# AdaLN feed-forward with a sign matrix on one core: a rebuilt head, with filler products between the turns of the sign blocks

### Which function is being tuned?

```python
def _cond(x, subjects, weights, bias):
    w, b = weights[subjects], bias[subjects]
    return jnp.einsum('bct,bcd->bdt', x, w) + b[:, :, None]

def _ffn(x, weight, gamma, beta, ln_weight, ln_bias):
    mean = jnp.mean(x, axis=-1, keepdims=True)
    var = jnp.mean(jnp.square(x - mean), axis=-1, keepdims=True)
    xn = (x - mean) * jax.lax.rsqrt(var + EPS) * ln_weight + ln_bias
    out = jnp.einsum('bsk,ok->bso', xn, jnp.sign(weight))
    return out * jnp.max(jnp.abs(weight)) * gamma + beta

out = x + _ffn(_cond(x, subject, cond_w, fside), weight, gamma, beta, ln_weight, ln_bias)
```

### Which lines change?

The constant shift no longer comes from TensorE. VectorE multiplies each block of signs with a row of ln_b and sums it (`dot_with_lnb`, eight of them, in pairs behind the windows of batches 2 to 5), a small transpose and a round trip through DRAM spread the result, and `make_shift` makes `out_shift` from it ahead of the window of batch 7. The outputs of batches 0 to 7 are stored without the shift; GpSimd issues accumulating transfers that add it to them in DRAM later. x of batch 0 and the projection matrices are loaded behind the second weight block; the bias is loaded as one row and spread by TensorE; GpSimd scales batch 0 and makes its low part; the first large product is that of batch 0, half by half, with the projection of batch 1 within it. The overall maximum goes through DRAM and VectorE instead of GpSimd. Between the turns of the sign blocks and behind the last one, TensorE makes products of 512 columns into an unused PSUM tile (`keep_busy`): three behind each of blocks 3 to 6, six behind block 7.

```diff
@@ -177,26 +198,51 @@
                     sp.dma_start(sq_own[q * Q:(q + 1) * Q, 0:NQ], sq_dram[:, :, q].rearrange("g d -> d g"),
                                  allow_slow_non_contiguous=True).then_inc(sq_got, 16)
 
-            for j in range(K):
+            def load_weights(j):
                 sp.dma_start(w_rows[:, j, :], weight[j * P:(j + 1) * P, :]).then_inc(w_loaded[j], 16)
+
+            load_weights(0)
+            load_weights(1)
             load(0, 0)
             sp.dma_start(subj_w[:], cond_w.rearrange("s c d -> c s d")).then_inc(subj_w_loaded, 16)
-            sp.dma_start(bias_dev[:], bias.rearrange("s d -> (s d)").partition_broadcast(P)
-                         .rearrange("p (s d) -> p s d", s=S)).then_inc(bias_loaded, 16)
+            for j in range(2, K):
+                load_weights(j)
             load(1, 1)
             sp.dma_start(out_gain[:], gamma.partition_broadcast(P)).then_inc(gamma_loaded, 16)
-            sp.dma_start(out_shift[:], beta.partition_broadcast(P)).then_inc(beta_loaded, 16)
-            for b in range(2, UNROLL):
-                load(b, b)
+            load(2, 2)
+            load(3, 3)
+            sp.wait_ge(w_max_step, 1)
+            sp.wait_ge(signed, 1)
+            sp.dma_start(lnb_row, ln_b.partition_broadcast(P)).then_inc(lnb_loaded, 16)
+            sp.wait_ge(w_max_step, 3)
+            sp.wait_ge(signed, 3)
+            sp.dma_start(beta_row, beta.partition_broadcast(P)).then_inc(beta_loaded, 16)
             sp.wait_ge(eps_made, 1)
             regroup_squares(0, first=True)
+
+            sp.wait_ge(w_max_step, K + 1)
+            sp.dma_start(w_max_dram.rearrange("(p a) -> p a", p=P), w_max_pairs[:]).then_inc(w_max_put, 16)
+            sp.wait_ge(w_max_put, 16)
+            sp.wait_ge(signed, 4)
+            sp.dma_start(w_max_rows, w_max_dram.partition_broadcast(P)).then_inc(w_max_got, 16)
             regroup_squares(1)
 
-            with sp.Fori(0, B // UNROLL - 1) as g:
+            def turn_around(b, slot):
+                store(b, slot % 2)
+                load(b + UNROLL, slot)
+                regroup_squares(b + 2)
+
+            for b in range(LATE):
+                turn_around(b, b % UNROLL)
+                if b == 4:
+                    sp.wait_ge(lnb_step, K + 1)
+                    for q in range(NQ):
+                        sp.dma_start(lnb_dram[:, q, :], lnb_turn[q * Q:q * Q + K, :]).then_inc(lnb_put, 16)
+                    sp.wait_ge(lnb_put, 16 * NQ)
+                    sp.dma_start(out_shift[:], lnb_dram.rearrange("k q d -> (k q d)").partition_broadcast(P))                      .then_inc(lnb_got, 16)
+            with sp.Fori(LATE // UNROLL, B // UNROLL - 1) as g:
                 for u in range(UNROLL):
-                    store(UNROLL * g + u, u % 2)
-                    load(UNROLL * g + (u + UNROLL), u)
-                    regroup_squares(UNROLL * g + (u + 2))
+                    turn_around(UNROLL * g + u, u)
             for b in range(B - UNROLL, B - 1):
                 store(b, b % 2)
...
+
+            sign(0)
+            sign(1)
             centre(0, 0, 1, False)
+            for j in range(2, 7):
+                sign(j)
+            high_part(0, 0, False)
+            sign(7)
             centre(1, 1, 1, False)
-            act.wait_ge(lnw_loaded, 16)
-            scale_and_square(0, 0, False, first=True)
+            square(0, 0, first=True)
...
+
+            def first_large_product():
+
+                pe.wait_ge(hi_done, 1)
+                pe.wait_ge(lo_done, 1)
+                for o in (0, HALF):
+                    pe.wait_ge(kept, 5 if o == 0 else K)
+                    for k in range(K):
+                        for part in (hi, lo):
+                            last = product_step(0, k, part, o)
+                        if o == 0 and k == 3:
+                            project(1, 1)
...
-            pe.wait_ge(kept, K)
+
+            pe.wait_ge(one_made, 1)
+            pe.wait_ge(bias_loaded, 16)
+            for o in (0, HALF):
+                last = nc.tensor.matmul(h_ps[:, o:o + HALF], one_row, bias_row[:, o:o + HALF],
+                                        start=True, stop=True)
+            last.then_inc(bias_spread, 1)
+            turn(0)
+            turn(1)
+            pe.wait_ge(bias_step, 2)
             pe.wait_ge(subj_id_loaded, 16)
             pe.wait_ge(subj_w_loaded, 16)
-            large_product(-1, 1, False, with_projection_of_0=True)
+            project(0, 0, first=True)
+            def keep_busy(j, steps):
+
+                for n in range(steps):
+                    nc.tensor.matmul(idle_ps[:], ident[:], w_sign[:, j, 0:HALF], start=True, stop=True)
+
+            for j in range(2, K):
+                turn(j)
+                if j >= 3:
+                    keep_busy(j, 3 if j < K - 1 else 6)
+            first_large_product()
 
             def window(i, u, steady):
                 project(i + 1, (u + 1) % 2)
-                large_product(i, u % 2, steady or i >= 1)
-
-            for i in range(UNROLL):
...
-                if j == 3:
-                    low_part(-1, 1, False)
-
-
-            dve.wait_ge(bias_loaded, 16)
-            nc.vector.tensor_scalar(h[:, 1, :], bias_dev[:].rearrange("p s d -> p (s d)"), float(T),
-                                    1.0 / T, ALU.mult, ALU.mult).then_inc(bias_step, 1)
+            dve.wait_ge(bias_spread, 1)
+            nc.vector.tensor_scalar(h[:, 1, :], h_ps[:], float(T), 1.0 / T, ALU.mult, ALU.mult)              .then_inc(bias_step, 1)
             dve.wait_ge(bias_step, 1)
-            nc.vector.tensor_tensor(bias_dev[:].rearrange("p s d -> p (s d)"),
-                                    bias_dev[:].rearrange("p s d -> p (s d)"), h[:, 1, :],
+            nc.vector.tensor_tensor(bias_dev[:].rearrange("p s d -> p (s d)"), h_ps[:], h[:, 1, :],
                                     ALU.subtract).then_inc(bias_step, 1)
             dve.wait_ge(bias_step, 2)
+            keep(0)
+            keep(1)
+            block_max(1)
             dve.wait_ge(subj_id_loaded, 16)
+            take_h(0, 0, False)
+            for j in range(2, K):
+                keep(j)
             block_max(2)
             block_max(3)
-            take_h(0, 0, False)
-            for j in range(4, 7):
-                block_max(j)
-            low_part(0, 0, False)
             sum_partitions(0, first=True)
+            block_max(4)
+            take_h(1, 1, False)
+            block_max(5)
+            block_max(6)
             block_max(7)
-            take_h(1, 1, False)
             dve.wait_ge(w_max_step, K)
-            nc.vector.tensor_reduce(w_max_row[:], w_max[:], AX.X, ALU.max).then_inc(w_max_step, 1)
-            dve.wait_ge(gamma_loaded, 16)
-            dve.wait_ge(w_max_done, 1)
-            nc.vector.tensor_scalar(out_gain[:], out_gain[:], w_max_all[:, 0:1], None, ALU.mult)\
-              .then_inc(gain_done, 1)
-
-            dve.wait_ge(gain_done, 1)
-            dve.wait_ge(big_done, 1)
-            nc.vector.tensor_tensor(scaled[:], big_ps[:, 1, :], out_gain[:], ALU.mult)\
-              .then_inc(big_read, 1)
-            dve.wait_ge(big_read, 1)
-            dve.wait_ge(beta_loaded, 16)
-            nc.vector.tensor_tensor(out_shift[:], scaled[:], out_shift[:], ALU.add)\
-              .then_inc(shift_step, 1)
-
+            nc.vector.tensor_reduce(w_max_pairs[:], w_max[:].rearrange("p (a b) -> p a b", b=2),
+                                    AX.X, ALU.max).then_inc(w_max_step, 1)
+            low_part(1, 1, False)
+            sum_partitions(1)
             variance(0, first=True)
-            low_part(1, 1, True)
-            sum_partitions(1)
-            dve.wait_ge(shift_step, 1)
-
-            def window(i, u, stores, steady):
+
+            def make_gain():
+
+                dve.wait_ge(w_max_got, 16)
+                nc.vector.tensor_reduce(w_max_all[:], w_max_rows, AX.X, ALU.max).then_inc(w_max_done, 1)
+                dve.wait_ge(gamma_loaded, 16)
+                dve.wait_ge(w_max_done, 1)
+                nc.vector.tensor_scalar(out_gain[:], out_gain[:], w_max_all[:, 0:1], None, ALU.mult)\
+                  .then_inc(gain_done, 1)
+                dve.wait_ge(gain_done, 1)
+
+            def dot_with_lnb(j):
+
+                dve.wait_ge(signed, K)
+                dve.wait_ge(lnb_loaded, 16)
+                dve.wait_ge(lnb_cleared, 1)
+                if j:
+                    dve.wait_ge(lnb_step, j)
+                nc.vector.scalar_tensor_tensor(lnb_signed, w_sign[:, j, :], 1.0, lnb_row,
+                                               ALU.mult, ALU.mult, accum_out=lnb_dot[:, j:j + 1])\
+                  .then_inc(lnb_step, 1)
+
+            def turn_dots():
+
+                dve.wait_ge(lnb_step, K)
+                nc.vector.transpose(lnb_turn[:], lnb_dot[:]).then_inc(lnb_step, 1)
+
+            def make_shift():
+
+                dve.wait_ge(lnb_got, 16)
```

(186 more changed lines are left out.)

16 lines of the change are left out of this document (6 added, 10 removed).

### What did one profiled run look like?

How to read it: one execution, slowest core, us unless ns; L and a number is a source line. 1 busy time by engine, 2 the same in 40 slices (tenths; PEclk the granted TensorE clock), 3 DMA queues, 4 the chain that set the end, 5 groups by cost and what they waited for, 6 DMA issues and landing times.

```text
span 1198.8 us, 21279 instructions
## 1 busy us (share of the span) xinstructions
PE 1179.8 (98%) x6240; PEld 1011.7 (84%) x6241; DVE 970.8 (81%) x1051; ACT 901.7 (75%) x1802; POOL 186.2 (16%) x137
## 2 busy tenths in 40 slices
PE   5999999999999999999999999999999999999998
PEld 4888888888888888888888888888888888888886
DVE  7888888878888878878878888887887888888786
ACT  6677877777777777777777777777777777777773
POOL 0011111111111111111111111111111111111111
PEclk8999999999999999999999999999999999999999
DMA  7143343343343333334334334333333433433342
GB/s 281 47 131 106 114 132 105 116 130 105 105 137 109 105 123 123 105 120 126 105 105 139 107 105 131 115 106 121 125 105 110 129 113 105 134 112 105 118 128 70
DMA packets 133884, 141.22 MB, mean 118 GB/s; under 512 B 98545, under 2 KB 99570, under 8 KB 133874
## 3 DMA queue, kind: packets, MB, share of 16 engines
q1 hardware_dynamic: 131792, 141.09, 37.6%
q10 hardware_dynamic: 2082, 0.01, 0.1%
HBM read 73.67 MB, written 67.37 MB: 118 GB/s over the span
## 4 chain that ended last, share of the span: by engine, by line
issue 95%; PE 1%; DVE 1%; DMA 1%; POOL 1%; POOLq 1%; ACT 0%; SPq 0%; DVEq 0%
POOL rstd L558 1%; PE big_ps L317 1%; DMA w_rows<-in_L_ffn_weight 1%; DVE signT L433 0%; PE h_ps L296 0%; POOLq L563 0%; POOLq L555 0%; ACT w_sign L261 0%; DMA sq_own<-sq_dram 0%; DVE scaled L531 0%; DMA sq_dram<-sq_group 0%; DVE ys L535 0%; DVE h L393 0%; SPq L177 0%; DVE lo L409 0%
## 5 line engine op out<-in xcount | busy, mean ns | idle before, releaser
L317 PE MATMUL big_ps<-signT,hi 128*128 128x512 f32 x2064 | 650.4, 396 | 4.6 <-DVE signT L433 2.5
L317 PE MATMUL big_ps<-signT,lo 128*128 128x512 f32 x2064 | 639.1, 390 | 0.0
L317 PEld LDWEIGHTS big_ps<-signT,lo 128*128 128x128 f32 x2064 | 387.7, 188 | 82.6
L317 PEld LDWEIGHTS big_ps<-signT,hi 128*128 128x128 f32 x2064 | 378.6, 188 | 78.2 <-issue 3.0
L247 ACT ACTIVATE hw<-h,lnw_t 128x128 f32<-128x128 f32 x1024 | 313.9, 389 | 75.9 <-DVE h L393 75.3
L558 POOL TENSOR_TENSOR rstd<-var_eps,neg_half 128x1 f32<-128x1 f32 x128 | 185.1, 1446 | 972.7 <-DVE var_eps L428 964.4
L224 ACT ACTIVATE x_copy<-xs 128x1024 f32<-128x1024 f32 x128 | 135.4, 1058 | 187.3 <-DMA xs<-in_x 187.3
L296 PEld LDWEIGHTS h_ps<-subj_w,xc 128*128 128x128 f32 x2048 | 250.0, 193 | 9.9
L296 PE MATMUL h_ps<-subj_w,xc 128*128 x2048 | 250.7, 276 | 0.0
L409 DVE TENSOR_TENSOR lo<-hw,hi 128x1024 fp32r<-128x1024 f32 x129 | 157.8, 1224 | 30.6 <-ACT hi L239 28.9
L373 DVE SCALAR_TENSOR_TENSOR scaled<-big_ps,rstd,out_gain 128x1024 f32<-128x1024 f32 x127 | 162.2, 1277 | 12.3 <-issue 10.6
(11 more groups left out here) (26 smaller groups left out, 51.5 us busy)
## 6 DMA issues: line engine op xcount, KB each, us to landing
xs<-in_x SPq DMA_DIRECT2D x128, 512.0 KB, 3.9
out<-ys SPq DMA_DIRECT2D x127, 512.0 KB, 2.9
sq_own<-sq_dram SPq DMA_DIRECT2D x512, 0.5 KB, 2.0
w_rows<-in_L_ffn_weight SPq DMA_DIRECT2D x8, 512.0 KB, 8.1
sq_dram<-sq_group SPq DMA_DIRECT2D x128, 2.0 KB, 1.4
subj_w<-in_L_cond_weights SPq DMA_DIRECT2D x1, 512.0 KB, 12.8
bias_dev<-in_fside_8xS SPq DMA_DIRECT2D x1, 512.0 KB, 13.6
out_gain<-in_L_ffn_gamma SPq DMA_DIRECT2D x1, 512.0 KB, 8.7
```

The source lines that it names most:

```text
L317: return nc.tensor.matmul(big_ps[:, par, o:o + HALF], part[:, par, k * P:(k + 1) * P], signT[:, k, o:o + HALF], start=(k == 0 and part is hi),
```

### How fast was the old version?

| | before |
|---|---|
| median of 3 runs | 1201.01 us (1199.47 to 1201.83) |
| the profiled execution | 1200.54 us, span 1198.8 us |
| TensorE busy | 1179.8 us (98%) |
| VectorE busy | 970.8 us (81%) |
| ScalarE busy | 901.7 us (75%) |
| GpSimd busy | 186.2 us (16%) |
| TensorE's granted clock, 10 to 20, 20 to 30, 30 to 40 us | 0.91, 0.75, 1.00 |
| busy in the 400 us from 100 to 500: TensorE, VectorE, ScalarE | 400.0, 327.2, 308.9 us |
| keeping one sign block, VectorE (four in a row from 14.83) | 4.61 us, 1.15 each |
| maximum of one weight block, VectorE (two in a row from 21.76) | 2.35 us, 1.18 each |
| x of batch 0 read first by ScalarE | 16.71 us |
| projection of batch 0 on TensorE | 3.62 us from 21.37 |

### What did the forecast say?

The prediction took TensorE to bound the steady part at 9.07 us a batch, unchanged, so only the head counted: -7.5 (earlier start) + 8 (dots) + 0.5 (shift and wait) = +1 us, giving 1202 us, from 1196 to 1208.

### What happened to the run time?

Run time went up by 1.4%.

The kernel after takes 1218.43 us (median of 4, 1216.63 to 1219.05) against 1200.93 us before (here the median of 4), a ratio of 1.0144 with a 95% interval of 1.0127 to 1.0162: 17.5 us slower. The prediction said 1202 us, from 1196 to 1208.

What follows compares the result with a forecast made beforehand.

Steps and rivals of the forecast that it cites:

- Only the head counts: Steady part: TensorE decides at 9.07 us a batch, unchanged; only the start up to gapless TensorE changes the time.
- The product of batch 1 starts 7.5 us earlier: Head: without TensorE's shift product, VectorE's fixed queue before batch 1's low part ends near 34.5 us; -7.5 us.
- The fillers cost nothing: Head: TensorE's filler products lie below VectorE's queue before the low part of batch 1, so they cost nothing.
- A window with two dots: Four VectorE windows: 2.5 us more makes each 11.1 us; TensorE idles about 2 us in each, +8 us.
- The rival: Dots fill VectorE's existing waits, half their time reaches TensorE, kernel 1197 us; chance of faster by over 0.2%: 0.32.
- Making the shift and the wait for x of batch 4: Before batch 8's low part: making the shift adds 2.4 us, the recurring wait about 2, both partly absorbed; +0.5 us.
- forecast at +1: Sum for the head, with batch 10's projection as yardstick: -7.5 + 8 + 0.5 = +1 us.

Runs made afterwards that it cites:

- the thin transfers: The eight accumulating transfers cut to 64 bytes a row instead of 4096, against the kernel after: 1202.36 us, ratio 1.0029 to the kernel before.

### Why was the prediction wrong, and how far it was right?

The main cause of the slowdown is one that the prediction never priced: the eight transfers by which the shift is added to the stored outputs of batches 0 to 7. Without them the kernel took 1202.9 us instead of 1218.4, and the nine batches in which they run took 81.66 us instead of 95.70, exactly as before the change.

- *"Only the head counts, until TensorE runs without gaps again."* This is the step that failed. The first accumulating transfer is issued at 145.2 us, the last at 222.2, and TensorE, without a gap there before the change, lost 14.0 us. The change's own text has the transfers; the prediction costed what goes through the engines and not what goes through the DMA queues.
- How they cost it. In each batch 2 KB of squares are put into DRAM and gathered back, and VectorE needs them before it makes the low part, for which TensorE waits. GpSimd issues a transfer of the shift right behind each inverse deviation, 2.3 us before the next put. The put then took 3.3 to 4.7 us until the gather could be issued, against 1.4 to 2.4 with nothing or a plain copy in flight. SyncE issues put, gather, store and load in order, so all that follow the put came later. VectorE's wait for the squares rose from 11.4 us over eleven windows to 24.6 over nine in the same 95 us, and its low part came late. Most of these batches took 10.2 to 11.2 us instead of 9.07, and behind the gaps the clock fell once more, 1.8 us.
- What it was not. With transfers of 64 bytes a row instead of 4096, the same issue and the same adding, the kernel took 1202.4 us. With plain copies of the full 512 KB it took 1202.8. So neither GpSimd's issue nor the bytes as such: it is the accumulation of many bytes.
- Why it hurts. A packet of 4096 bytes took 0.33 us when accumulated and 0.16 when copied (medians of 1024 packets each), and the transfer stayed in flight for 6.2 us instead of 3.1. With nothing in its way the put has its packets on the DMA engines 0.8 to 1.0 us behind its issue. The plain copies were over by then. The accumulating ones ended 2.5 to 3.0 us behind the issue of the put, and the put's last packet started within 0.1 us of that end each time. Its own packets took 0.01 us each with either. The gather then followed 0.6 to 1.9 us behind the last packet instead of mostly 0.4.
- *The product of batch 1 starts 7.5 us earlier, set by VectorE's queue.* Right in mechanism and size: 8.2 us earlier, at 33.83, waiting for the low part at the end of a queue without gaps; 34.5 was forecast.
- *The fillers cost nothing.* These are TensorE's unused products between the turns. Without them the kernel took 1215.8 us: the difference to 1218.4 can't be told from nothing, as the intervals overlap. With them the granted clock from 20 to 30 us was 1.00, without them 0.66, and the product of batch 0 ended 2.5 us sooner. Of that gain nothing was left at the projection of batch 10, since VectorE paces the batches in between.
- *A window with two dots (VectorE's products of a sign block with the row of ln_b) takes 11.1 us, and TensorE loses 8 us over four.* Right. Measured: 11.1 us, and 8.0 lost from batch 5 to batch 9. Leaving the dots out brought the projection of batch 10 forward by 9.2 us and the kernel to 1210.7.
- *The rival: the dots fill VectorE's waits, and only half of their time counts.* Where they stand they do not; VectorE still waited 2.40 us for the high part. Moved ahead of the low part, with nothing left out, they gave 1214.4 us and brought that projection forward by 2.7: a part of their cost. In the medians that is 4.0 us, with intervals that overlap.
- *Making the shift and the wait for x of batch 4 give +0.5 net of slack.* Too small. Between batches 9 and 10 another 3.8 us went: a gap of 1.9 behind the making of the shift and, behind a row of gaps, a fall of the granted clock for 3 us that cost another 1.9. That fall was not foreseen. The head alone was thus forecast at +1 and stood at +3.7 us at the projection of batch 10, and the kernel without the late transfers indeed took 0.23% more than the one before, 2.8 us (0.12 to 0.35%). That the kernel without these transfers took close to the 1202 us of the forecast is in part luck: two terms were too small, the head's gain (9.2 at the projection of batch 2 against 7.5) and this one (3.8 against 0.5), and they lie on opposite sides.

The Trainium skill, "TensorE: Matmul & The Clock Gate", Part 1, describes two states of TensorE's clock, 1.2 GHz when idle and 2.4 GHz when busy. By that, the trace agrees: the pair of products took 1.05 us in the spell and 0.62 outside it.

The Trainium skill, "DMA: Bandwidth & Descriptors", Queues, rings and completion order, says that every DMA engine takes turns among its queues and drains a whole packet of one before it switches. That would let a small put be held up by packets in another queue that are slow to finish. The trace fits it: from 159.15 to 161.00 us only the accumulating transfer's queue was served, though the put had been issued, and the put's packets ran as that transfer ended. The packet records name no engine, so turns of single engines are not shown.

What stays open: why an accumulated packet takes twice as long, and why the put's landing also came later once its packets had run (the gather 0.6 to 1.9 us behind them instead of mostly 0.4). An accumulating transfer issued right behind the gather, so that it never meets the put, would tell whether the place alone is at fault; it was not run. Nor is the 0.6 us explained that VectorE idled ahead of h in just these windows.

### What carries over to other kernels?

Work taken off the busy engines and given to the DMA queues isn't free because the mean DMA share is low (37% here). Ask what small transfer on the critical path is issued while it is in flight; eight accumulating transfers of 512 KB cost 14 us, 1.75 us each, mainly through a 2 KB put. Moving work to an engine that is 81% busy over the whole kernel costs its full time once the little slack is used, where its window is nearly as long as the period: 2.5 us of dots in a window of 8.6 cost 2 us each time at a period of 9.07. And a row of short gaps in TensorE can cost a spell at the lower clock on top, about 1.9 us a time here.

### What did the runs show of the hardware?

- A 512 KB transfer from SBUF that accumulates into DRAM took a median of 6.2 us from issue to landing (4.8 to 6.7), and a plain one at the same place 3.1. Its packets of 4096 bytes took 0.33 us each against 0.16. Its issue on GpSimd took 0.87 us against 0.58.
- The 128 packets of a 2 KB put on another queue started 0.8 to 1.0 us behind its issue, and 1.9 to 3.1 us behind it where an accumulating transfer of 512 KB was in flight: they ran as that transfer ended, and no slower.
- TensorE's granted clock fell although no single gap was longer than 2.4 us. In the kernel after, it fell behind six gaps of 1.3 to 2.0 us, one in each batch of 10.7 to 11.3 us; before the change, one gap of 1.47 us and one of 0.31 left it at 1.00. The size and number of the gaps do not settle it: with the thin transfers it fell behind gaps of 1.2 and 1.9 us (0.66 from 65 to 70 us), and with the dots left out a gap of 2.7 us left it at 1.00.
- Eighteen bf16 products of 512 columns into an unused PSUM tile, between and behind the turns of the blocks, were enough to have the first f32 products run at 0.39 us instead of 0.63.
